# Attention with row maxima over pairs of banks, a causal term added by TensorE, and unrolled groups

**Trace summary.** One profiled execution on the slowest core, in us unless ns is written; L12 is line 12 of the kernel. 1 busy time (PEld: TensorE's weight loads), 2 busy tenths in 40 slices (PEclk: granted clock), 3 DMA queues, 4 the chain that ended last, 5 costly groups with the idle time before them and its releaser, 6 DMA issues. The chain is left out here.

```text
span 822.4 us, 16432 instructions
## 1 busy us (share of the span) xinstructions
PE 686.4 (83%) x4276; PEld 319.9 (39%) x4324; DVE 541.7 (66%) x1718; ACT 460.9 (56%) x1002; POOL 224.0 (27%) x329
## 2 busy tenths in 40 slices
PE   0844397999999979999989999999987889968992
PEld 0522021333333323333333333333323766746672
DVE  3998396888888858888868888888500758210111
ACT  1454003777777747767757767767875554323440
POOL 8557000121122111121121221221222001760553
PEclk9976555999999989999999999999998859998996
DMA  6234522010110110210210101200081501443430
GB/s 112 80 140 139 174 86 83 19 55 26 65 57 27 62 63 14 71 38 36 72 45 32 67 24 55 69 5 2 3 210 45 114 1 40 141 136 124 141 108 16
DMA packets 65321, 57.47 MB, mean 70 GB/s; under 512 B 31569, under 2 KB 58962, under 8 KB 62928
## 3 DMA queue, kind: packets, MB, share of 16 engines
q1 hardware_dynamic: 54080, 48.08, 19.0%
q0 software_dynamic: 2560, 6.03, 2.0%
q10 hardware_dynamic: 8592, 2.30, 1.3%
HBM read 34.65 MB, written 21.64 MB: 68 GB/s over the span
## 5 line engine op out<-in xcount | busy, mean ns | idle before, releaser
L818 ACT ACTIVATE probs<-psum 128x512 f32<-128x512 f32 (+3 forms) x768 | 323.5, 498 | 147.7 <-PE psum L728 118.9
L707 PE MATMUL psum<-KS,QS 72*128 72x512 bf16 (+3 forms) x768 | 245.2, 350 | 45.3 <-PEq L293 20.2
L872 DVE CUSTOM_DVE_ANT_0 psum<-psum,causal 128x128 f32<-128x128 f32 (+3 forms) x512 | 246.1, 503 | 39.4 <-PE psum L707 38.2
L728 PE MATMUL psum<-QS,KS 128*128 128x512 bf16 (+3 forms) x720 | 217.8, 330 | 6.4 <-ACT probs L818 5.4
L876 DVE TENSOR_REDUCE firstmax<-psum 128x1 f32<-128x512 f32 x256 | 175.9, 687 | 52.4 <-PE psum L707 51.9
L743 PE MATMUL psum<-probs,VS 128*32 128x512 f32 (+3 forms) x1536 | 166.7, 506 | 8.3 <-issue 7.5
L685 POOL TENSOR_SCALAR_AFFINE_SELECT probs<-probs 128x512 f32<-128x512 f32 x128 | 81.4, 636 | 319.8 <-ACT probs L818 319.8
L728 PEld LDWEIGHTS psum<-QS,KS 128*128 128x128 bf16 x768 | 73.1, 97 | 190.4 <-ACT probs L818 135.9
L707 PEld LDWEIGHTS psum<-KS,QS 72*128 72x128 bf16 x768 | 74.6, 99 | 130.3 <-DVE rowmax L872 42.9
L872 DVE DVE_READ_ACCUMULATOR2_ANT rowmax<- 128x1 f32 x512 | 71.7, 140 | 0.6
L1236 POOL DMA_INDIRECT sorted_rows<-rowbuf,slot x32 | 31.5, 985 | 69.4 <-DVE slot L1427 59.9
(11 more groups left out here) (160 smaller groups left out, 613.3 us busy)
## 6 DMA issues: line engine op xcount, KB each, us to landing
QS<-q_parts SPq DMA_DIRECT2D x48, 192.0 KB
KS<-k_parts SPq DMA_DIRECT2D x48, 192.0 KB
sorted_rows<-empty SPq DMA_DIRECT2D x1, 4112.0 KB, 17.8
w_s<-in_L_ffn_w_dram SPq DMA_DIRECT2D x16, 256.0 KB, 4.6
VS<-v_columns SPq DMA_DIRECT2D x16, 236.0 KB
q_parts<-parts SPq DMA_DIRECT2D x8, 384.0 KB, 2.6
k_parts<-parts SPq DMA_DIRECT2D x8, 384.0 KB, 3.3
v_columns<-vwin SPq DMA_DIRECT2D x8, 334.0 KB, 3.7
```

The costliest lines, as they stand in the source:

```text
L707: pe.matmul(rows[buf][:, 0:w], QS[0:STACK, g, h, qt * P:(qt + 1) * P], KS[0:STACK, g, h, c * 512:c * 512 + w], start=True, stop=True).then ...
L728: pe.matmul(cols[c % COLS][:, 0:n], KS[:, g, h, kt * P:(kt + 1) * P], QS[:, g, h, q0:q0 + n], start=True, stop=True).then_inc(s_cols, 1)
L818: act.activation(probs[:, r % 4, h, 0:n], cols[(r * HG + h) % COLS][:, 0:n], ACT.Exp).then_inc(s_exp, 1)
L872: dve.tensor_tensor_reduce(tile, tile, causal[:, 512 - n:], 1.0, MASKED, ALU.add, ALU.max, rowmax[:, w, qt, h:h + 1]).then_inc(s_max, 1)
```

**Timings so far.**

- time, median of 3 runs: 824.39 us (824.26 to 825.68)
- span of the profiled execution: 822.4 us
- TensorE matmul (PE) busy: 686.4 us (83%)
- VectorE (DVE) busy: 541.7 us (66%)
- ScalarE (ACT) busy: 460.9 us (56%)
- GpSimd (POOL) busy: 224.0 us (27%)

**Task.**

```python
y = _layernorm(x, ln_w, ln_b)
q = jnp.einsum('bsd,hde->bhse', y, wq)
k = jnp.einsum('bsd,hde->bhse', y, wk)
v = jnp.einsum('bsd,hde->bhse', y, wv)
scores = jnp.einsum('bhse,bhte->bhst', q, k) / math.sqrt(HEAD)
causal = jnp.triu(jnp.full((seq_len, seq_len), -jnp.inf, dtype=scores.dtype), k=1)
weights = jax.nn.softmax(scores + causal, axis=-1)
attn = jnp.einsum('bhst,bhte->bshe', weights, v)
```

**Change tried.** Row scores are now made in units of two heads: two pieces in two neighbouring PSUM banks, and one VectorE instruction takes the maxima of both (24 units a group in place of 48 pieces). The mask of a last chunk is no longer added by VectorE: TensorE first writes the product of an identity and a bfloat16 triangle of 128 columns into the bank and then adds the scores to it. The maxima are joined and negated in one VectorE instruction, and a group's 96 columns of parts are transposed at once in place of eight transposes of 12. The row ring is two pairs of banks (four in all), shared by row scores, the turned maxima and the turned outputs; outputs are accumulated in one bank in place of two. The row work runs ahead by one group and 13 units of the next, and the turn of the maxima stands two units after a group's last one. All 16 groups are written out, without a loop.

```diff
+LEAD = 13
+BEFORE_TURN = 2
+MASKED_BY_PE = (0, 1, 2, 3)
...
+def row_units(tiles):
+    wide = [(qt, False, hs) for qt in range(tiles // 2, tiles) for hs in range(2)]
+    last = [(qt, True, hs) for hs in range(2) for qt in sorted(range(tiles), key=lambda t: -(t % 4))]
+    out = []
+    while wide or last:
+        out += last[:1] + wide[:1] + last[1:2]
+        wide, last = wide[1:], last[2:]
     return out
+def unit_width(unit):
+    return (unit[0] % 4 + 1) * P if unit[1] else 512
+def unit_cost(unit):
+    return 2 * unit_width(unit) + (400 if unit[1] and unit[0] % 4 not in MASKED_BY_PE else 150)
...
+    ring = rows(0, 0, NU) + rows(1, 0, BEFORE_TURN) + [("turn", 0)] + rows(1, BEFORE_TURN, LEAD)
...
+        work = rows(i + 1, LEAD, NU) + rows(i + 2, 0, BEFORE_TURN)
+        work += [("turn", i + 1)] * (i + 1 < groups) + rows(i + 2, BEFORE_TURN, LEAD)
...
+                if i > 0 and (k, h) == (1, 2):
+                    ring.append(("out", i - 1, 1))
+                    done += out_cost
+                if (k, h) == (ends[0] + 2, 0):
+                    ring.append(("out", i, 0))
+                    done += out_cost
+                spent += cost[HG * k + h]
+                while at < len(work):
+                    need = unit_cost(units[work[at][2]]) if work[at][0] == "row" else 0
+                    if (done + need / 2) * whole > spent * total:
+                        break
+                    ring.append(work[at])
+                    done += need
+                    at += 1
...
+                pool.tensor_copy(triangle[:], causal[:, 512 - P:]).then_inc(s_init, 1)
...
+        cand = sb("cand", [P, 2, T, HG, 2])
...
+        mrow = sb("mrow", [MROWS, 2, P], BF16)
...
+        cols = [psum[:, 4 + i] for i in range(COLS)]
+        outs = psum[:, 7]
...
+                def load_maxima(j):
+                    sp.wait_ge(s_mrow, j + 1)
+                    for p in range(PARTS):
+                        sp.dma_start(QS[STACK + p:STACK + p + 1, j % G].rearrange("p h (t q) -> p (h t) q", q=P),
+                                     mrow[p * HG * T:(p + 1) * HG * T, j % 2]).then_inc(s_ml[j % G], 16)
...
+                def row_piece(buf, j, u):
+                    g = j % G
+                    qt, last, hs = units[u]
+                    n = unit_width(units[u])
+                    k0 = (qt + 1) * P - n if last else 0
+                    for x in range(2):
+                        h, bank = 2 * hs + x, psum[:, 2 * buf + x]
+                        seeded = last and qt % 4 in MASKED_BY_PE
+                        if seeded:
+                            pe.matmul(bank[:, n - P:n], identb[:], triangle[:], start=True, stop=False, skip_group_check=True)
+                        piece = pe.matmul(bank[:, 0:n], QS[0:STACK, g, h, qt * P:(qt + 1) * P],
+                                          KS[0:STACK, g, h, k0:k0 + n], start=not seeded, stop=True, skip_group_check=True)
+                    piece.then_inc(s_rows, 1)
+                def turn_maxima(buf, j):
+                    pe.wait_ge(s_negm, j + 1)
+                    pe.transpose(psum[0:MROWS, 2 * buf].bitcast(BF16)[:, 0:P], negm[:, j % 2].rearrange("p c h t -> p (c h t)"),
+                                 identb[:]).then_inc(s_mturn, 1)
+                def turn_out(buf, i, qh):
+                    pe.wait_ge(s_oevac, 2 * i + qh + 1)
+                    for t in range(NT):
+                        last = pe.transpose(psum[:, 2 * buf, t * P:(t + 1) * P], osum[:, qh, t * P:(t + 1) * P], ident[:])
+                    last.then_inc(s_oturn, 1)
+                def fill(n):
+                    x = ring[n]
+                    if n >= 2:
+                        before = ring[n - 2]
+                        if before[0] == "row":
+                            pe.wait_ge(s_max, before[1] * NU + before[2] + 1)
+                        elif before[0] == "turn":
+                            pe.wait_ge(s_mrow, before[1] + 1)
+                        else:
+                            pe.wait_ge(s_norm, 2 * before[1] + before[2] + 1)
+                    if x[0] == "row":
+                        if x[2] == 0:
+                            pe.wait_ge(s_ld[x[1] % G], 16 * NLD * (x[1] // G + 1))
+                        row_piece(n % 2, *x[1:])
...
+                def values(i, k):
+                    g, R = i % G, i * NR + k
+                    qh, kt, q0, n = rounds[k]
+                    if kt == 0 and 2 * i + qh > 0:
+                        pe.wait_ge(s_oevac, 2 * i + qh)
...
+                for n in slots[None]:
+                    fill(n)
...
+                        values(i, k)
+                        j, r = divmod(i * NR + k + AHEAD, NR)
...
+                            if j < GROUPS:
+                                col(j, r, h)
+                            for n in slots[i, k, h]:
+                                fill(n)
...
+                def evac(i, qh):
+                    act.wait_ge(s_pv, i * NR + ends[qh] + 1)
+                    act.activation(osum[:, qh], outs, ACT.Copy).then_inc(s_oevac, 1)
...
+                            if h == 1 and k in ends:
+                                evac(i, ends.index(k))
...
+                def maxima(buf, j, u):
+                    qt, last, hs = units[u]
+                    n = unit_width(units[u])
+                    c = cand[:, j % 2, qt, 2 * hs:2 * hs + 2, 0 if last else 1]
+                    pair = psum[:, 2 * buf:2 * buf + 2, 0:n]
+                    if last and qt % 4 not in MASKED_BY_PE:
+                        wait_apart(dve, s_rows, j * NU + u + 1, s_passed_dve)
+                        for x in range(2):
+                            ins = dve.tensor_tensor_reduce(pair[:, x], pair[:, x], causal[:, 512 - n:], 1.0, MASKED, ALU.add, ALU.max,
+                                                           c[:, x:x + 1])
+                        ins.then_inc(s_max, 1)
                     else:
+                        dve.wait_ge(s_rows, j * NU + u + 1)
+                        dve.reduce_max(c, pair, AX.X).then_inc(s_max, 1)
+                def join(j):
+                    dve.wait_ge(s_max, (j + 1) * NU)
+                    dve.tensor_reduce(negmax[:, j % 2].rearrange("p h t -> p t h"), cand[:, j % 2], AX.X, ALU.max,
+                                      negate=True).then_inc(s_whole, 1)
...
-                with dve.Fori(0, B - 1) as b:
-                    for g in range(G):
-                        step(*plus(b, g + 1), G, (b, g))
-                for g in range(1, G):
-                    step(B - 1, g, G - g, (B - 1, g - 1))
-                norm(B - 1, G - 1, 1)
...
+                for n, x in enumerate(ring):
+                    if x[0] == "row":
+                        maxima(n % 2, *x[1:])
+                        if x[2] == 0 and x[1] > 0:
+                            join(x[1] - 1)
+                        if x[2] == NU - 1 and x[1] == GROUPS - 1:
+                            join(x[1])
+                    elif x[0] == "out":
+                        norm(n % 2, *x[1:])
```

More of the change, by code:

```diff
@@ L42, in attention_plan @@
             rounds.append((qh, kt, q0, (qh + 1) * half - q0))
[L44 to L85, removed]
-    return out
+    return rounds
@@ new lines, in attention_plan, with rows @@
+def attention_plan(rounds, units, groups, HG):
+    NR, NU = len(rounds), len(units)
+    def rows(j, u0, u1):
+        return [("row", j, u) for u in range(u0, u1)] if j < groups else []
+    ring = rows(0, 0, NU) + rows(1, 0, BEFORE_TURN) + [("turn", 0)] + rows(1, BEFORE_TURN, LEAD)
+    slots = {None: range(len(ring))}
+    ends = [max(k for k, r in enumerate(rounds) if r[0] == qh) for qh in range(2)]
+    out_cost = 1000
+    total = sum(unit_cost(u) for u in units) + 2 * out_cost
+    for i in range(groups):
+        work = rows(i + 1, LEAD, NU) + rows(i + 2, 0, BEFORE_TURN)
+        work += [("turn", i + 1)] * (i + 1 < groups) + rows(i + 2, BEFORE_TURN, LEAD)
+        cost = []
+        for k in range(NR):
+            for h in range(HG):
+                cost.append(rounds[(k + AHEAD) % NR][3] + 150 + (2 * rounds[k][3] if h == 0 else 0))
+        whole, spent, done, at = sum(cost), 0, 0, 0
+        for k in range(NR):
+            for h in range(HG):
+                begin = len(ring)
+                if i > 0 and (k, h) == (1, 2):
[12 more added lines that the diff above has]
+                    at += 1
+                if (k, h) == (NR - 1, HG - 1):
+                    ring += work[at:]
+                slots[i, k, h] = range(begin, len(ring))
+    slots["end"] = range(len(ring), len(ring) + 1)
+    ring.append(("out", groups - 1, 1))
+    return ring, slots
@@ L110, in build @@
     assert D == P and H * HD == P and S % 512 == 0
[L112 to L120, removed]
+    rounds = attention_rounds(S)
+    units = row_units(T)
+    ring, slots = attention_plan(rounds, units, B * G, HG)
+    NR, NU = len(rounds), len(units)
```

(219 more changed lines are left out.)

146 lines of the change are left out of this document (57 added, 89 removed).

**Forecast.** The prediction took no engine as full in the steady attention, with a group staying at about 30 us. Its sum was 824 - 12 (loop edges) - 8 (opening) + 5 (full groups) = 809 us, range 787 to 831.

**After the run.** Change in run time: +6.2%.

The changed kernel takes 875.97 us (median of 4 runs, 873.85 to 880.84) against 825.03 us before: ratio 1.0619, 95% interval 1.0595 to 1.0643. It is 51 us slower. The profile is of the slowest of the four runs, 880.84 us.

A forecast was written before the change was run, and what follows sets the result against it.

The forecast's parts named there:

- Back edges of the loop, 12 us: At the loop's two back edges TensorE loses 7 and 5.5 us; writing all groups out should remove that 12 us.
- VectorE saves 3 us a group: In the row maxima, half as many instructions, each about 0.15 us fixed, save about 3 of VectorE's 25 us a group.
- The opening saves 8 us: In the opening, where only VectorE and the maxima run, fewer and earlier-ending units save about 8 us.
- TensorE itself needs about 26 us a group, and 28 to 29 with the causal products: In steady attention, about 30 us a group less 3.7 us idle row-score loads gives 26; causal products raise it to 28-29.
- A causal product costs 0.06 to 0.1 us of TensorE's time, 2 to 3.5 us a group: 32 added products of 128 columns a group cost TensorE 2 to 3.5 us, less 0.5 for seven transposes dropped.
- The early turn may hold TensorE for a microsecond, so a group stays at 30 us, give or take one: Two units behind the maxima, their turn may block TensorE about 1 us; waits for VectorE shrink, so a group stays 30 us.
- About 13 full groups add up to about 5 us more: Over about 13 full groups of steady attention, the kernel was to gain about 5 us in time.
- The way to the other side: TensorE becomes the limit, products cost 0.1 us each, the early turn blocks: group 32 us, kernel 834; chance of slower 0.26.

**Why the prediction was wrong.**

The forecast was 809 us: a group of heads was to stay at about 30 us. It took 34.1 us or more, and the kernel 876.0 us.

The main cause of the 51 us over the kernel before is where the turn of the maxima, the transpose of a group's split maxima, stands in TensorE's program. The change put it two units of row scores behind a group's last one. VectorE's join and GpSimd's five steps end 2.2 us after the join starts, TensorE runs out of work sooner, and it stands idle for 2.65 us in nearly every group; in five groups of the profiled run the granted clock then falls towards half speed, for another 11.7 us. With the turn four units behind, and nothing else changed, the kernel took 848.6 us in place of 876.0. With the turn six units behind and a row lead of 17 units for 13, it took 846.6 us: 29.4 of the 51 us. A group then took 32.41 us: the wait for GpSimd was gone, but TensorE waited 2.3 us a group for VectorE to free a pair of banks, against 0.6 us in the changed kernel, so more than half of the wait came back at another place.

The causal products on TensorE are the second term: left out of the row maxima as well, the kernel took 831.0 us, 15.6 us less. The two terms do not simply add: with the turn left at two units, leaving the products out made the kernel 8.7 us slower.

With both away the kernel is still 0.75% slower than before, although it has no loop edges. In that run's trace TensorE waits 2.4 us a group for VectorE to free one of two pairs of banks, and 0.3 us for the single output bank; in four undisturbed groups before, with three banks for row scores and two for outputs, it waited 1.1 us and nothing. That the ring of two pairs is the third term is argued from these waits; no run gave it more banks, since all eight are in use.

The points of the prediction:

- "Back edges of the loop, 12 us": right. Two groups in the middle of the kernel before were 6.3 and 4.5 us longer than their neighbours, 10.8 us together, and no loop edge is left.
- "VectorE saves 3 us a group": near in size and worth nothing. Its busy time fell from 25.9 to 23.2 us a group, but it then waited for TensorE's row scores. That the size came out is partly luck: the fixed price of an instruction, 0.15 us, was read from durations that overlap; from start to start one saved is worth about 0.06 us.
- "The opening saves 8 us": half. The first outputs were copied at 150.6 us in place of 154.6. VectorE, busy all 18 us from 100 to 118 us before, was busy 15.05 us of them now and waited for TensorE, which ran at a granted clock of 0.50 there in both kernels.
- "TensorE itself needs about 26 us a group, and 28 to 29 with the causal products": this reading failed. The 3.7 us taken off were idle time of the weight loads, which overlap with matmuls. The matmuls were busy 29.1 of 30.5 us in four undisturbed groups, and waited 1.1 us a group for VectorE:

```profile
154.57:276.52 121.95, 116.45 (x828) 44.17 (x832) 103.59 (x341) 88.54 (x205) 25.84 (x52) 1.00 0.14 47
...
PE psum L707 <- DVE firstmax L876: 2.5, 12, 0.3
PE psum L707 <- DVE rowmax L872: 1.8, 8, 0.3
```

- "A causal product costs 0.06 to 0.1 us of TensorE's time, 2 to 3.5 us a group": in the trace one takes 0.058 us of its place, the lower end, but leaving all out shortened a group by 1.07 us only, from 32.41 to 31.34, half of the lower bound.
- "The early turn may hold TensorE for a microsecond, so a group stays at 30 us, give or take one": this step failed, and it is the one that decided. The mechanism was named and sized at well under half. The trace of the kernel before showed the same chain, 2.6 us from the join's start to the last split step, and 4.0 us from the join to the transposes; the new order left 2.3 us from the join to the transpose, all of it the chain itself. The fall of the clock behind such a wait was not thought of, though the kernel before showed it too, behind the 4.19 us that TensorE stood still at a loop edge (granted clock 0.60 from 296 to 301 us).
- "About 13 full groups add up to about 5 us more": no step gives this 5 us, since a group was to stay at 30 us. The shortest groups took 3.6 us more each.
- The way to the other side, "TensorE the limit and the turn blocking, 32 us a group, 834 us", had the right two terms and was too cheap: 34.07 us and 876.

A gap that repeats in every group invites the thought of too few buffers; the Trainium skill, "Perfetto Trace Analysis", section "Optimization Strategy", says that such consistent bubbles can mean that. Here the largest bubble was order: with the same banks the wait for GpSimd ended when the turn moved. The smaller ones that then appeared, at most 0.8 us each ahead of an item that takes a pair of banks, fit the page's reading, which no run here put to the test.

**What to carry to other kernels.**

Where an engine's program holds an item that waits for a chain through other engines, count the microseconds of that chain, and the microseconds of its own work placed in between; a distance in units means less when units change their length. Look at the order of every engine in the chain: with the turn four units behind, a mask placed ahead of the split on GpSimd kept 0.78 us of the wait alive, and 1.65 us when VectorE also added the causal term. Read an engine's spare time from its own idle rows, not from those of loads that overlap with its work. And work taken from VectorE, which was not the limit, bought nothing here, while a wait of TensorE cost its length and, in some groups, the clock behind it.

**What the runs showed of the hardware that was not expected.**

With the turn's wait in place, taking the 32 causal products a group away from TensorE made the kernel slower, 884.7 us against 876.0: the granted clock stood at 0.50 for ten microseconds behind one turn and fell behind the others too, where the changed kernel kept 1.00 behind eight of its turns with the same idle time of 2.65 us ahead of each. Here a thinner load on TensorE around a wait cost more than the load.

A maximum over two banks in one VectorE instruction took 1222 ns for 1024 columns, but the next instruction started 1.14 us after it (300.62 and 301.76 us of the changed kernel). One of 512 columns in one bank took 687 ns before, with the next 0.60 us after its start (101.39 and 101.99 us). So durations on VectorE overlap, and one instruction saved is worth about 0.06 us, where the durations alone would give 0.15 us.
